# A fourth halving on VectorE, and half as many identity matmuls per group

**Profiler page.** The page is one execution under the profiler, slowest core; times in us unless marked ns, Lnnn a source line. Parts: engine busy times, 40 slices in busy tenths (PEclk is TensorE's granted clock), DMA queues, the critical chain, the costliest instruction groups (busy, mean ns, idle before and its releaser), DMA issues.

```text
span 2970.7 us, 40882 instructions; the slowest of 8 cores (2958.1 to 2970.7 us)
## 1 busy us (share of the span) xinstructions
PE 2899.2 (98%) x14496; PEld 1314.3 (44%) x14496; DVE 2679.1 (90%) x2606; ACT 2121.5 (71%) x2115; POOL 476.5 (16%) x680
## 2 busy tenths in 40 slices
PE   6899999999999999999999999999999999999999
PEld 2344444444444444444444444444444444444444
DVE  4899999999999999999999999999999999999812
ACT  5778889898899889988887888885554554555411
POOL 0011111111111111111111111112222222222210
PEclk9999999999999999999999999999999999999999
DMA  8766558777766677766665666679889989999876
GB/s 235 234 179 183 139 153 202 186 185 175 174 166 165 152 177 171 172 143 146 142 155 126 156 147 155 147 201 276 241 269 325 263 247 333 272 260 288 267 211 205
DMA packets 242439, 595.77 MB, mean 201 GB/s; under 512 B 19648, under 2 KB 111808, under 8 KB 226752
## 3 DMA queue, kind: packets, MB, share of 16 engines
q0 software_dynamic: 97056, 400.09, 53.3%
q1 hardware_dynamic: 144464, 192.97, 20.9%
q10 hardware_dynamic: 720, 0.10, 0.0%
HBM read 225.05 MB, written 83.89 MB: 104 GB/s over the span
## 4 chain that ended last, share of the span: by engine, by line
PE 81%; DVE 7%; DMA 5%; issue 4%; ACT 3%; SPq 0%; DVEq 0%; POOL 0%; ACTq 0%; POOLq 0%
PE pb L1059 25%; PE pb L1023 25%; PE pb L1025 25%; PE pb L1093 3%; PE pb L1073 2%; DMA wring<-wd_pk 2%; ACT E_b L656 1%; DVE E_b L839 1%; DVE E_b L830 1%; PE pb L1016 1%; DMA fin<-s_d 1%; DVE bst L716 1%; DVE z L847 1%; DMA fuse_d<-gs 1%; DVE z L856 1%
## 5 line engine op out<-in xcount | busy, mean ns | idle before, releaser
L1023 PE MATMUL pb<-xn,wring 128*128 128x512 bf16 x4096 | 1559.2, 381 | 6.8 <-DMA wring<-wgu_pk 4.3
L1025 PE MATMUL pb<-xn,wring 128*128 128x512 bf16 x4096 | 1558.6, 381 | 0.0
L656 ACT ACTIVATE E_b<-E_b 128x4096 bf16<-128x4096 bf16 x256 | 924.2, 3610 | 27.3 <-DVE E_b L839 26.6
L1023 PEld LDWEIGHTS pb<-xn,wring 128*128 128x128 bf16 x4096 | 401.6, 98 | 499.0 <-issue 57.6
L1025 PEld LDWEIGHTS pb<-xn,wring 128*128 128x128 bf16 x4096 | 401.9, 98 | 447.7 <-issue 5.5
L830 DVE TENSOR_TENSOR E_b<-qkv 128x4096 bf16<-128x4096 bf16 x256 | 584.9, 2285 | 11.1 <-PE pb L1093 10.6
L839 DVE TENSOR_TENSOR E_b<-E_b,smax 128x4096 bf16<-128x4096 bf16 x256 | 584.7, 2284 | 0.1
L887 DVE TENSOR_TENSOR E_b<-E_b,u_b 128x4096 bf16<-128x4096 bf16 x256 | 584.7, 2284 | 0.1
L1059 PE MATMUL pb<-xn,wring 128*128 128x512 bf16 x2320 | 517.8, 379 | 3.1 <-DMA wring<-wd_pk 3.1
L1059 PE MATMUL pb<-xn,wqkv_b 128*128 128x512 bf16 x1776 | 397.2, 379 | 2.8 <-ACT us L621 1.6
L847 DVE TENSOR_TENSOR z<-E_b 128x2048 bf16<-128x2048 bf16 x256 | 312.1, 1219 | 75.9 <-ACT E_b L656 75.9
(11 more groups left out here) (69 smaller groups left out, 1732.4 us busy)
## 6 DMA issues: line engine op xcount, KB each, us to landing
E_b<-E_b POOLq DMA_DIRECT2D x328, 512.0 KB, 5.7
wring<-wgu_pk POOLq DMA_DIRECT2D x88, 1024.0 KB, 5.7
wring<-wd_pk POOLq DMA_DIRECT2D x145, 512.0 KB, 6.7
wqkv_b<-wd_pk POOLq DMA_DIRECT2D x111, 512.0 KB, 7.0
fuse_d<-gs SPq DMA_DIRECT2D x128, 256.0 KB, 4.9
xn<-fuse_d SPq DMA_DIRECT2D x16, 2048.0 KB, 13.9
qkv<-qkv_d SPq DMA_DIRECT2D x124, 256.0 KB, 6.9
qkv_d<-fin SPq DMA_DIRECT2D x48, 512.0 KB, 5.2
```

The lines of the kernel that those rows point to most:

```text
L656: e.activation(ev, ev, AF.Exp)._wait_ge(v_msub, t + 1).then_inc(a_exp, 1)
L1023: e.matmul(pb[2 * (u % 2)][:, 0:TT], wring[:, w + c * 128:w + (c + 1) * 128], rv, start=(c == 0), stop=(c == CH - 1))
L1025: o = e.matmul(pb[2 * (u % 2) + 1][:, 0:TT], wring[:, w + (CH + c) * 128:w + (CH + c + 1) * 128], rv, start=(c == 0), stop=(c == CH - 1))
```

**Old kernel.**

| what | value |
|---|---|
| measured, three runs | 2973.59 us (2971.07 to 2976.24) |
| the profiled execution: its own time; span of the slowest core | 2972.25 us; 2970.7 us |
| spans of the eight cores | 2958.1 to 2970.7 us, mean granted clock 0.994 to 0.997 |
| TensorE matmul busy | 2899.2 us (98%), 14496 instructions |
| VectorE busy | 2679.1 us (90%), 2606 instructions |
| ScalarE busy | 2121.5 us (71%), 2115 instructions |
| VectorE busy in 1000 to 1500, 1500 to 2000, 2500 to 2971 us | 478.6 of 500, 479.4 of 500, 328.5 of 471 us |
| DMA engines' mean busy share in 1500 to 2000, 2000 to 2500 us | 0.63, 0.95 |
| largest waits of TensorE | 19.7 us, L999 for ScalarE's xn (14 times); 13.6 us, L987 for ScalarE's fin; 4.3 us, L1023 for weights by DMA |

**Reference program.**

```python
# x: 16384 tokens x 2048; C = 32 chunks of K = 64
xn = layernorm(x)
qkv = einsum('nlck,cki->nlci', xn as chunks, Wqkv) + bqkv
scores = einsum('nlcd,nled->nldce', q, k) / 8          # per token and d: a 32 x 32 matrix
attn = softmax(scores, axis=-1)                        # over e
ctx = einsum('nldcm,nlcd->nldm', attn, v)
s = transpose(ctx) @ Wout + bout
g = silu(((silu(xn @ w_gate * s_gate) * (xn @ w_up * s_up)) @ w_down) * s_down)
y = x + s * g                                          # w_gate, w_up: 2048 x 8192, w_down: 8192 x 2048, int8
```

**Patch.** The four partial sums that are left of a group's 32 exponentials are halved once more by VectorE, from `z3` into a new `z4` of two rooms, and two identity matmuls add the last two in place of four. `z3` keeps one room. The new instruction of group t-2 stands in VectorE's list behind the multiply of group t. The sums move from 48 to 54 steps after the group's start, the reciprocal from 50 to 55, and the pitches of the groups are set anew: wider by 0.1 to 0.4 steps up to step 4096, and narrower by 0.5 from there.

```diff
--- before.py
+++ after.py
@@ -98,7 +98,7 @@
 WGU_END = [max(u for u in range(NU) if wgu_of(u) == k) for k in range(N_WGU)]
 
 G0 = 60
-PITCH = [(0, 22.3), (560, 21.9), (2448, 22.7), (4096, 23.4)]
+PITCH = [(0, 22.6), (560, 22.3), (2448, 22.8), (4096, 22.9)]
 
 
 def bases():
@@ -117,8 +117,8 @@
 
 
 D_EXP = 12
-D_SUM = 48
-D_RZ = 50
+D_SUM = 54
+D_RZ = 55
 D_ACC = 83
 D_PROJ = 112
 D_NEAR = 124
@@ -242,7 +242,8 @@
         E_b = sb("E_b", [128, NROOM * 4096], BF16)
         z1 = sb("z1", [128, NZ * 2048], BF16)
         z2 = sb("z2", [128, 1024], BF16)
-        z3 = sb("z3", [128, 2 * 512], BF16)
+        z3 = sb("z3", [128, 512], BF16)
+        z4 = sb("z4", [128, 2 * 256], BF16)
         qkv = sb("qkv", [128, 2 * 4096], BF16)
         smax = sb("smax", [128, 2 * CH * 64], BF16)
         khl = sb("khl", [128, 128], BF16)
@@ -347,6 +348,7 @@
         v_l1 = sem("v_l1")
         v_l2 = sem("v_l2")
         v_l3 = sem("v_l3")
+        v_l4 = sem("v_l4")
         v_u = sem("v_u")
         v_uE = sem("v_uE")
         v_fuse = sem("v_fuse")
@@ -860,12 +862,19 @@
 
             def halve_third(t):
                 l2 = z2[:, :].rearrange("p (i f) -> p i f", i=2)
-                b3 = t % 2 * 512
-                l3 = z3[:, b3:b3 + 512].rearrange("p (i f) -> p i f", i=2)
+                l3 = z3[:, :].rearrange("p (i f) -> p i f", i=2)
+                if t:
+                    e.wait_ge(v_l4, t)
+                e.tensor_tensor(l3, l2[:, :, 0:256], l2[:, :, 256:512],
+                                ALU.add)._wait_ge(v_l2, t + 1).then_inc(v_l3, 1)
+
+            def halve_fourth(t):
+                l3 = z3[:, :].rearrange("p (i f) -> p i f", i=2)
+                l4 = z4[:, t % 2 * 256:(t % 2 + 1) * 256].rearrange("p (i f) -> p i f", i=2)
                 if t >= 2:
                     e.wait_ge(p_z, t - 1)
-                e.tensor_tensor(l3, l2[:, :, 0:256], l2[:, :, 256:512],
-                                ALU.add)._wait_ge(v_l2, t + 1).then_inc(v_l3, 1)
+                e.tensor_tensor(l4, l3[:, :, 0:128], l3[:, :, 128:256],
+                                ALU.add)._wait_ge(v_l3, t + 1).then_inc(v_l4, 1)
 
             def scale_v(t):
                 s, i = t // 8, t % 8
@@ -921,6 +930,8 @@
                     n_max = 13
                 if t < NG:
                     multiply(t)
+                if 0 <= t - 2 < NG:
+                    halve_fourth(t - 2)
                 if 0 <= t - 3 < NG:
                     scale_v(t - 3)
                 if t < NG:
@@ -1063,15 +1074,15 @@
                     o.then_inc(p_wd, 1)
 
             def sums(t):
-                e.wait_ge(v_l3, t + 1)
+                e.wait_ge(v_l4, t + 1)
                 if t:
                     e.wait_ge(a_rz, 2 * t - 1)
                 else:
                     e.wait_ge(a_q, 24)
-                l3 = z3[:, (t % 2) * 512:(t % 2 + 1) * 512].rearrange("p (i e n) -> p i e n", i=2, e=4)
-                for k in range(4):
-                    o = e.matmul(pb[6][:, (t % 2) * 128:(t % 2 + 1) * 128], ident[:, :], l3[:, :, k, :],
-                                 start=(k == 0), stop=(k == 3))
+                l4 = z4[:, t % 2 * 256:(t % 2 + 1) * 256].rearrange("p (i e n) -> p i e n", i=2, e=2)
+                for k in range(2):
+                    o = e.matmul(pb[6][:, (t % 2) * 128:(t % 2 + 1) * 128], ident[:, :], l4[:, :, k, :],
+                                 start=(k == 0), stop=(k == 1))
                 o.then_inc(p_z, 1)
 
             def project(t):
```

**Predicted.** The prediction took TensorE, busy for 98% of the span, to set the time: 2973.6 us less 28 for the matmuls plus 3 for VectorE's halving gives 2949 us, range 2943 to 2971 us.

**Effect.** The kernel now needs 0.55% more time.

| | kernel before | with the change |
|---|---|---|
| measured | 2974.88 us (2971.07 to 2976.24, 4 runs) | 2992.43 us (2984.25 to 2993.26, 4 runs) |
| ratio, 95% interval | | 1.0055 [1.0035, 1.0075] |
| the profiled execution: its time; span of the slowest core | 2972.25; 2970.7 us | 2984.25; 2982.7 us |
| TensorE, VectorE, ScalarE busy | 2899.2, 2679.1, 2121.5 us | 2876.1, 2731.2, 2119.0 us |
| mean span of the eight cores | 2966.8 us | 2977.6 us |

The kernel became slower by about half a per cent.

What follows compares the result with a forecast made beforehand.

Steps and rivals of the forecast that it cites:

- The saving of two of four identity matmuls per group: On TensorE: two identity matmuls fewer in each of 256 groups, 512 at 54 ns, saves 28 us, all on the path.
- The halving fits into VectorE's idle time but for 3 us: On VectorE: a 128x256 sum per group, 292 ns, up to 75 us in all, hidden in idle time except some 3 us.
- the stretch that the prediction called the tightest: 1184 to 1980 us, 76 groups: 19 us of VectorE room left for 17 to 22 us of added sums.
- The wider pitch only gives room, and the reciprocals run later with time to spare: Pitch 22.8 for 22.7 steps gives VectorE about 4 us in 1184 to 1980 us; reciprocals 5 steps later, weighing further off.
- The strongest way to the slower side: VectorE without room, exponentials behind reciprocals, sums holding TensorE: 38 us back against 28 saved, 2984 us; slower by over 0.2%: 0.08.

**Why the prediction was wrong.**

**Main cause.** The forecast was 2949 us, 2943 to 2971, and the kernel took 2992.43 us. The change saved its matmuls and lost more than that, most of it to the order in which ScalarE works through its list. One PSUM bank takes the results of the q, k, v projection (144 single matmuls, the chunks, one every 13 steps), and TensorE can't start a chunk before ScalarE has copied the one before out of it, the eviction. ScalarE also takes exponentials of 3.6 us, silus, and the evictions of the gate and up matmuls (a unit each 16 steps) and of the transposes, which use the same bank, all in the order of its list. With the change TensorE waited 16.5 us a core for that bank in place of 1.6. The new pitches alone, put into the kernel before, cost 13 us (2986.0 us against 2973.2), and taking them out of the change gives 18 us back (2974 us against 2992.4). With the whole change but without VectorE's new addition, so with fewer matmuls and no new work at all, the kernel still took 2978.8 us. That it is where the streams stand against each other, and not the amount of work or room: moving the chunks by five steps in the kernel before, with all else the same, cost 36 us (3012.1 us), and the waits for the bank rose to 32.3 us a core.

One sum of the measured steps, each time less that of the kernel before in its session: two of four identity matmuls left out, 29 us less; sums and reciprocals later by 6 and 5 steps, 12 us more; fourth halving, 18 us more, which is level with the kernel before; new pitches, 17 us more. So the later steps and the pitches are 29 of the 47 us lost, and VectorE's new addition 18. The steps are not independent: with the new pitches the halving cost 10 to 13 us. A session's kernel before differs from the other's by 2 us, and so can each step.

**The saving of two of four identity matmuls per group, forecast at 28 us: right.** It was read from one timeline row, 54 ns for each of 512 matmuls, and the kernel before without these matmuls took 2943.75 us, 29 us less.

**The halving fits into VectorE's idle time but for 3 us: its duration was right, its cost too small.** The form took 283 ns (292 forecast), and in the stretch that the prediction called the tightest the new pitch kept nearly the whole saving, 8.6 us over the 2000 steps from 2350 to 4350; at the old pitch there, 0.1 steps less, only 2.5 us of it stayed. The prediction charged 3 us; at the old pitches the halving cost 16 to 18 us in all, at the new ones 10 to 13. Its visible part is the sums' wait for VectorE, 8.8 us a core, and nearly all of that falls in the first 600 us, where VectorE also has layer norm (busy for 194.13 of the 200 us from 200 us on), and behind 2100 us, about step 4350. A balance over a stretch says nothing of a single late group.

**The wider pitch only gives room, and the reciprocals run later with time to spare: this is the step that failed.** Both were weighed for VectorE alone and put at no cost; measured, they cost 17 and 12 us (the latter with the sums, which moved with the reciprocals). They also set where ScalarE's exponential (3.6 us), unit evictions, silu and table loads stand against each other and ahead of the eviction that TensorE needs within 13 steps. At 21.9 steps, 19 groups take 416 steps, as do 13 pairs of units and 32 chunks: the order repeats, and before it was a good one, with 2.5 short waits a core. At 22.3 steps it changes along the stretch and passes through bad ones: 11 waits a core of up to 2.4 us. On one core 19 chunks had both an exponential and a silu ahead of their eviction, for 7 before. The later sums and reciprocals, at the old pitches and without the halving, cost most in the first 550 steps, where the transposes' wait for the same bank went from 20 to 27 us. There the reciprocals stood 1 to 2 steps ahead of an exponential in place of 6 to 7; that this and not the sums' own move makes the wait was not tested.

**The strongest way to the slower side, named at 2984 us: the right sign, the wrong carrier.** It had exponentials start behind reciprocals, but let them hurt through VectorE and the sums. Its carrier had a part, 8.8 us a core of waits of the sums. But without the fourth halving the kernel with all other parts of the change still took 2978.8 us, with 16.0 us of waits a core for the chunks' bank. ScalarE's own work had no term in the sum. It is busy for 71% of the whole span, but from 600 to 1000 us in the kernel before for 90%:

```profile
600.00:1000.00 400.00, 399.17 (x1981) 180.67 (x1979) 384.18 (x358) 359.51 (x375) 59.43 (x74) 1.00 0.72 174
```

The columns are TensorE, its weight loads, VectorE, ScalarE and GpSimd busy, then clock and DMA.

**Left open.** With the new pitches some 3 to 5 us are lost from step 5150 to 5550, where the down matmuls' weights arrive by DMA; no run took that apart. Why the pitches cost 17 to 18 us in the change and 13 us in the kernel before is known only in part: the waits for the chunks' bank rose by 11.9 us a core in the first and by 9.5 in the second. At the start they give some 5 to 6 us back in both (steps 0 to 550), while the transposes' waits get shorter. A few us of the whole change are in neither TensorE's waits nor its clock.

**What to carry to other kernels.**

Where several periodic streams share an in-order engine and one of them has a single buffer, treat every change of a period or an offset as a change of that engine's order: lay the lists out and look at what stands ahead of the eviction that the bottleneck waits for. An engine busy for 71% on average can hold up one that is busy for 98%. When a change bundles a saving with a new timing, time the saving alone and the timing alone: here the first was worth 29 us and the second, with its new work, cost some 47.

**What the runs showed that was not expected.**

A shift of the 144 chunks of the q, k, v projection by five steps, 2.4 us, moves the whole kernel by 1.2%. And the waits of TensorE came with a greater loss than their own length: with the shift, 32.3 us of waits for the chunks' bank in place of 1.6 came with 39.6 us more in the mean span of the cores (3006.4 for 2966.8 us), an estimated 6 us of it by the clock, which fell from 0.9949 to 0.9930 in the mean.

A switch of ScalarE's table cost about 1.3 us here: in the timeline of the kernel after the load starts at 1177.81 us and takes 1.28, 0.02 us behind the exponential's end, and the silu starts at 1179.11. The Trainium skill, "ScalarE: Activation LUTs", section "What ACT_TABLE_LOAD costs", gives about 1283 ns for the load, which the trace has to the nanosecond (128 loads ahead of the silus, 1283 ns each in the mean), and about 1380 ns for a drain beside it. No gap of that size stands on either side of this load, so here the measured time counts.
